# A decoder layer on one core: later value batches, other queues for the first loads, and causal masks on VectorE

## The diff under test

Three parts. The value batches of VectorE's steps come 19 steps behind their scores, not 13, and none later than the last of ScalarE's. The causal mask leaves TensorE: VectorE multiplies the diagonal blocks of the exponentials by ones and zeros, six calls (eight blocks) a pair, woven between the key splits. And the first loads change queues and order: the two biases go first on ScalarE's queue, with the context behind them; the queries of self-attention and the loads needed late go over GpSimd's queue; the head selector is turned by TensorE rather than loaded transposed.

```diff
-SHARED_LAG = 13
+SHARED_LAG = 19
...
-        due = lambda p, b: p * self.n + b[-1] + (SHARED_LAG if b[-1] in self.shared else lag)
+        self.diagonals = [(s, [q[3] for q in self.steps[s] if causal and q[2] == q[0] * P]) for s in range(self.n)]
+        self.diagonals = [d for d in self.diagonals if d[1]]
+        due = lambda p, b: min(p * self.n + b[-1] + (SHARED_LAG if b[-1] in self.shared else lag), PAIRS * self.n + lag)
...
-                diagonal = [q for q in pl.steps[s] if pl.causal and q[2] == q[0] * P]
-                for a in range(2):
-                    for i, (kt, x, q0, at) in enumerate(diagonal):
-                        pe.matmul(ps[:, 2 * (k % SLOTS) + a, at:at + P], identb[:, :], trib[:, :],
-                                  start=i == 0, stop=False, skip_group_check=True)
...
-                                         qs[rows, p, q0:q0 + m], start=not diagonal, stop=True, skip_group_check=True)
+                                         qs[rows, p, q0:q0 + m], start=True, stop=True, skip_group_check=True)
...
+                if pl.causal:
+                    pe.wait_ge(sem(n + "_masked"), pl.masked(p, steps[-1]))
...
+        def mask_diagonal(dve, pl, p, i):
+            n = pl.name
+            s, columns = pl.diagonals[i]
+            dve.wait_ge(sem(n + "_exped"), p * pl.n + s + 1)
+            for at in columns:
+                block = ring[:, (p * pl.n + s) % RING, :].rearrange("p (a n) -> p a n", a=2)[:, :, at:at + P]
+                last = dve.tensor_tensor(block, block, bass.AP(keep, 0, [[P, P], [0, 2], [1, P]]), ALU.mult)
+            last.then_inc(sem(n + "_masked"), 1)
...
             load_keys(sp, SELF, 0)
-            queries_sp(sp, "self")
...
             ld(w["q1"][:, :], A["w_q1"], "ld_q1")
-            for n in ("q1", "k1"):
-                ld(bcol[n][:, :], A["b_" + n], "ld_bcol")
...
                 pool.memset(vx[pl.name][:, :, :, HD:VW], 1.0).then_inc(sem("v_ones"), 1)
+            queries_sp(pool, "self")
+            (the ten loads "ld_late", moved here from ScalarE's queue)
...
                     bounds_pe(pe, "self")
+                    pe.wait_ge(sem("self_q_ready"), 1)
+                    pe.transpose(ps[0:H, 0, 0:P], hblk[:, :], ident[:, :]).then_inc(sem("hsel_turned"), 1)
...
             ld = lambda dst, src, s: act.dma_start(dst, src).then_inc(sem(s), 16)
+            for n in ("q1", "k1"):
+                ld(bcol[n][:, :], A["b_" + n], "ld_bcol")
             ld(w["k1"][:, :], A["w_k1"], "ld_k1")
+            act.wait_ge(sem("ld_bcol"), 32)
             for i in range(0, len(CH), LOADED):
...
-            act.dma_start(hsel[:, :], bass.AP(A["c_hblk"].tensor, 0, [[1, H], [H, P]]), allow_slow_non_contiguous=True)\
-                .then_inc(sem("ld_late"), 16)
...
             for p in range(PAIRS):
...
+                mask_diagonal(dve, SELF, p, 0)
+                if p >= 1:
+                    evict(dve, SELF, p - 1)
+                if p >= 2:
                     dve.wait_ge(sem("k_stored"), 48 * (p - 1))
                 ch.link(dve.tensor_copy(parts[0], src))
+                mask_diagonal(dve, SELF, p, 1)
                 ch.link(dve.tensor_tensor(kp_tmp, src, parts[0], ALU.subtract))
+                mask_diagonal(dve, SELF, p, 2)
                 ch.link(dve.tensor_copy(parts[1], kp_tmp))
                 dve.tensor_tensor(parts[2], kp_tmp, parts[1], ALU.subtract).then_inc(sem("k_split"), 1)
                 dve.wait_ge(sem("k_split"), p + 1)
+                mask_diagonal(dve, SELF, p, 3)
+                mask_diagonal(dve, SELF, p, 4)
                 for i in range(2 * p + 2, min(2 * p + 4, 2 * PAIRS)):
                     extremum(i)
-                evict(dve, SELF, p)
+                mask_diagonal(dve, SELF, p, 5)
+            evict(dve, SELF, PAIRS - 1)
```

More of the change, by code:

```diff
@@ L111, in summed, with masked @@
         return max(self.counts[p, i] for i in range(len(self.batches)))
+    def masked(self, p, s):
+        return p * len(self.diagonals) + sum(d[0] <= s for d in self.diagonals)
     def wide(self, s):
@@ L186, in build @@
         trib = sb("trib", [P, P], BF16)
+        keep = sb("keep", [P, P])
         hblk = sb("hblk", [P, H])
@@ L784, in _ @@
                 pool.memset(vx[pl.name][:, :, :, HD:VW], 1.0).then_inc(sem("v_ones"), 1)
+            queries_sp(pool, "self")
+            ld(mk[:, :], A["mask"][0, :].rearrange("(p j) -> p j", p=P), "ld_late")
+            ld(xn[:, :, :], A["x"][0].rearrange("(t p) c -> p t c", p=P), "ld_late")
+            for n in ("o1", "q2", "o2"):
+                ld(w[n][:, :], A["w_" + n], "ld_late")
+            ld(bcol["q2"][:, :], A["b_q2"], "ld_late")
+            for n in ("o1", "o2"):
+                ld(brow[n][:, :], bass.AP(A["b_" + n].tensor, 0, [[0, P], [1, D]]), "ld_late")
+            ld(wg[:, :], A["wg"], "ld_late")
+            ld(tri8[:, :, :], bass.AP(A["c_tri8"].tensor, 0, [[0, P], [E, E], [1, E]]), "ld_late")
             for p in range(PAIRS):
@@ L850, in _ @@
             pe.wait_ge(sem("self_shift"), 1)
+            pe.wait_ge(sem("hsel_set"), 1)
             scores_and_values(pe, SELF)
-            pe.wait_ge(sem("ld_late"), 16 * 11)
+            pe.wait_ge(sem("ld_late"), 16 * 10)
             spread_pe(pe, "self")
@@ L935, in _ @@
                 ld(ctxT[:, c:c + m], A["ctxT"][:, c:c + m], f"ld_ctx{i // LOADED}")
-            act.wait_ge(sem("ld_bcol"), 32)
             act.wait_ge(sem("self_kv_projected"), 1)
@@ L948, in _ @@
                     .then_inc(sem("k_evicted"), 1)
[L950 to L957, removed]
-            act.dma_start(hsel[:, :], bass.AP(A["c_hblk"].tensor, 0, [[1, H], [H, P]]), allow_slow_non_contiguous=True)\
-                .then_inc(sem("ld_late"), 16)
-            ld(tri8[:, :, :], bass.AP(A["c_tri8"].tensor, 0, [[0, P], [E, E], [1, E]]), "ld_late")
             exponentials(act, SELF)
@@ L1003, in _ @@
             dve.wait_ge(sem("ld_const"), 64)
+            ch.link(dve.tensor_scalar(keep[:, :], trib[:, :], 0.0, None, ALU.is_equal))
             bound_keys_dve(dve, ch, "self")
             shift_dve(dve, "self")
+            dve.wait_ge(sem("hsel_turned"), 1)
+            dve.tensor_copy(hsel[:, :], ps[0:H, 0, 0:P]).then_inc(sem("hsel_set"), 1)
             by_head = lambda v: v.rearrange("p (t h d) -> p t h d", h=H, d=HD)
@@ L1033, in _ @@
                     .then_inc(sem("cross_v_ready"), 1)
-            dve.wait_ge(sem("ld_late"), 16 * 11)
+            dve.wait_ge(sem("ld_late"), 16 * 10)
             ch.link(dve.tensor_scalar(mku[:, :], mk[:, :], MASKED, None, ALU.mult))
@@ L1042, in _ @@
                     dve.wait_ge(sem("ctx_v_projected"), len(CH))
-                elif p >= 2:
+                mask_diagonal(dve, SELF, p, 0)
+                if p >= 1:
+                    evict(dve, SELF, p - 1)
+                if p >= 2:
                     dve.wait_ge(sem("k_stored"), 48 * (p - 1))
                 ch.link(dve.tensor_copy(parts[0], src))
+                mask_diagonal(dve, SELF, p, 1)
                 ch.link(dve.tensor_tensor(kp_tmp, src, parts[0], ALU.subtract))
+                mask_diagonal(dve, SELF, p, 2)
                 ch.link(dve.tensor_copy(parts[1], kp_tmp))
```

## The program it belongs to

```python
def attention(q, k, v, mask):                 # 16 heads of 8
    return softmax(q @ k.T / sqrt(8) + mask) @ v

x = layernorm(x + attention(x wq, x wk, x wv, causal) @ wo + bo)          # 1024 x 1024
x = layernorm(x + attention(x Wq, ctx Wk, ctx Wv, mask * -1e9) @ Wo + bo) # 1024 x 6404
router = x @ Wg                               # top 2 of 8, softmax over the two
h = silu(x @ W1) * (x @ W2)                   # per expert, and once shared
x = layernorm(x + sum_e(w_e * h_e @ W3_e) + hs @ Ws3)
```

## Where the time went without the edit

| | before |
|---|---|
| median of three runs | 1024.44 us |
| profiled execution | 1027.01 us, span 1025.2 us |
| TensorE busy | 901.1 us (88%) |
| ScalarE busy | 811.0 us (79%) |
| VectorE busy | 794.8 us (78%) |
| GpSimd busy | 63.7 us (6%) |
| first score of self-attention | 48.3 us |
| last value batch of self-attention ends | 139.0 us |
| first score of cross-attention | 177.0 us |
| last value batch of cross-attention ends | 902.9 us |
| chain that ended last | PE 46%, ACT 31%, issue 11%, DVE 5%, DMA 4% |

### Profiler output for the unedited kernel

The page is one execution under the profiler, slowest core; times in us unless marked ns, Lnnn a source line. Parts: engine busy times, 40 slices in busy tenths (PEclk is TensorE's granted clock), DMA queues, the critical chain, the costliest instruction groups (busy, mean ns, idle before and its releaser), DMA issues.

```text
span 1025.2 us, 15410 instructions
## 1 busy us (share of the span) xinstructions
PE 901.1 (88%) x6022; PEld 219.9 (21%) x6022; DVE 794.8 (78%) x963; ACT 811.0 (79%) x890; POOL 63.7 (6%) x108
## 2 busy tenths in 40 slices
PE   6899964999999999999999999999999999937996
PEld 3522222111111111111111111111111111104442
DVE  5745468779788989888888888888988888856455
ACT  3278832999999999999999999999999999911221
POOL 3011200000000000000000000000000000000000
PEclk9999985899999999999999999999999999967998
DMA  5743423811221131122112212211311111130900
GB/s 205 122 125 107 142 75 86 215 40 33 72 63 33 36 90 57 33 67 67 33 33 85 65 33 65 57 44 33 100 47 36 33 36 50 33 110 7 222 0 20
DMA packets 28271, 72.00 MB, mean 70 GB/s; under 512 B 9930, under 2 KB 13770, under 8 KB 26900
## 3 DMA queue, kind: packets, MB, share of 16 engines
q0 software_dynamic: 7872, 40.59, 13.1%
q1 hardware_dynamic: 15012, 25.99, 9.9%
q10 hardware_dynamic: 5312, 4.41, 1.5%
HBM read 58.41 MB, written 11.38 MB: 68 GB/s over the span
## 4 chain that ended last, share of the span: by engine, by line
PE 46%; ACT 31%; issue 11%; DVE 5%; DMA 4%; SPq 2%; ACTq 0%; DVEq 0%
ACT ring L316 31%; PE ps L286 18%; PE ps L258 18%; PE ps L892 4%; PE ps L903 2%; DVE dens L506 1%; PE ps L252 1%; DMA b_k<-in_b_k 1%; DMA kst_self<-kscr_self 1%; DMA dens<-oev 1%; SPq L482 1%; SPq L355 1%; PE ps L524 1%; DVE xn L551 0%; PE ps L516 0%
## 5 line engine op out<-in xcount | busy, mean ns | idle before, releaser
L316 ACT ACTIVATE ring<-ps 128x1024 f32<-128x1024 f32 (+1 forms) x832 | 769.7, 1057 | 64.2 <-PE ps L258 63.7
L286 PE MATMUL ps<-ring,vx_cross 128*9 128x512 f32 x3008 | 394.4, 596 | 0.5 <-ACT ring L316 0.5
L258 PE MATMUL ps<-region_q,region_k 52*128 52x512 bf16 x1632 | 299.9, 388 | 60.9 <-ACT ring L316 18.1
L258 PEld LDWEIGHTS ps<-region_q,region_k 52*128 52x128 bf16 x1632 | 71.8, 93 | 499.9 <-ACT ring L316 448.9
L334 DVE SCALAR_TENSOR_TENSOR lane<-lane,region_q 128x1024 f32<-128x1024 f32 x129 | 158.0, 1225 | 4.4
L324 DVE TENSOR_SCALAR region_q<-ps 128x1024 int32<-128x1024 f32 x64 | 78.4, 1225 | 85.5 <-PE ps L258 85.5
L334 DVE SCALAR_TENSOR_TENSOR bound_queries<-bound_queries,region_q 128x1024 f32<-128x1024 f32 x63 | 77.2, 1225 | 2.2
L286 PEld LDWEIGHTS ps<-ring,vx_cross 128*9 128x9 f32 x3008 | 44.8, 88 | 96.8 <-issue 81.1
L981 ACT ACTIVATE ring<-ps 128x512 f32<-128x512 f32 (+1 forms) x28 | 16.6, 596 | 52.9 <-PE ps L892 52.9
L892 PE MATMUL ps<-xT,region_m 128*128 128x512 f32 (+1 forms) x112 | 54.2, 609 | 1.3 <-DVE wT L1159 1.3
L286 PE MATMUL ps<-ring,vx_self 128*9 128x512 f32 (+3 forms) x384 | 55.4, 494 | 0.0
(11 more groups left out here) (154 smaller groups left out, 566.1 us busy)
## 6 DMA issues: line engine op xcount, KB each, us to landing
kst_self<-in_mask POOLq DMA_DIRECT2D x32, 400.5 KB, 3.5
yn<-in_mask POOLq DMA_DIRECT2D x24, 400.5 KB, 3.5
kscr_cross<-region_k POOLq DMA_DIRECT2D x24, 204.0 KB, 3.4
region_k<-kscr_cross SPq DMA_DIRECT2D x16, 306.0 KB
kTscr<-region_m POOLq DMA_DIRECT2D x8, 408.0 KB, 4.6
region_k<-kscr_cross SPq DMA_DIRECT2D x16, 204.0 KB
region_m<-in_mask POOLq DMA_DIRECT2D x1, 3202.0 KB, 19.1
yn<-in_mask POOLq DMA_DIRECT2D x8, 398.5 KB, 5.9
```

Of the source, the lines that this page charges most:

```text
L258: last = pe.matmul(ps[:, 2 * (k % SLOTS) + a, at:at + m], kst[n][rows, (p % 2) * pl.width + kt * P:(p % 2) * pl.width + (kt + 1) * P], qs[ ...
L286: ins = pe.matmul(ps[row:row + VW, 6 + p % 2, q0 - x * BANK:BANK], head, weights, start=piece == first if not pl.causal else kt == 0, stop ...
L316: act.activation(out, banks, ACT.Exp).then_inc(exped, 1)
```

## Timing with the edit

Run time went down by 3.2%.

The changed kernel takes 991.67 us (median of four runs, 990.34 to 993.27) against 1024.79 us for the kernel before (1023.2 to 1025.67): ratio 0.9679, 95% interval 0.9656 to 0.9702.

What follows compares the result with a forecast made beforehand. It took TensorE as never idle in self-attention, with ScalarE's exponentials next, and ScalarE as waiting on scores in cross-attention. Masks 9, start 2.5, keys 2 and cross-attention 8 us off 1024.4 gave 1003 us, range 992 to 1014.

Steps and rivals of the forecast that it cites:

- Cross-attention: VectorE's value batches at 13 steps idle ScalarE 0.87 us twice a pair; 19 steps save 14 us at most, 8 counted.
- That the later batches end no wait for data: In cross-attention no wait of TensorE on VectorE's lanes appears, so a later value batch ends no wait for data.
- Masks moved from TensorE to VectorE: In self-attention, removing TensorE's mask matmuls saves 1.1 us a pair, about 9 us over eight pairs.
- The caution against the full 1.9 us: Mask matmuls cost 1.9 us a pair, but VectorE now works in order between exponentials and value batches: 1.1 counted.
- Late loads: Way to a slower kernel: behind GpSimd's queries they hold VectorE's first mask; with 11.5 us pairs, some 1028 us; slower 0.03.
- Start: With the bias first on its queue, VectorE's query work ends before the keys come, bounds come sooner: about 2.5 us saved.
- Keys of the second pair: Pair 1's scores waited 1.97 us for keys SyncE issued behind the queries; GpSimd taking the queries saves about 2 us.

## Looking back

### Why the prediction was right in its direction and wrong in its size

**Cross-attention: the mechanism was right, its size was forecast at a third of the measured one (8 against 24 us); this is the step that failed.** The forecast was that a value batch of VectorE, 13 steps behind its scores, falls on the step of VectorE's next score and starves ScalarE, and that 19 steps would end this. It priced only the two of four batches a pair that also met one of ScalarE's batches, at 0.87 us each, 14 us at most, and then counted 8 us of it without a reason from a row. In the trace with 13 steps all four batches of a pair make ScalarE wait: 0.87 + 0.87 + 0.67 + 0.54 = 2.95 us a pair, 23.6 us over eight pairs. This is the main cause of the measured outcome: putting only this constant back to 13 took 23.2 us from the gain (1014.89 against 991.67 us), and changing only it in the kernel before gave 23.9 us (1000.95 against 1024.86 us). Meeting one of ScalarE's batches was the wrong condition: with 19 steps that still happens twice a pair, and ScalarE, at 192 exponentials in a row, shows no gap. With 13, 19 and 26 steps alike, the gaps came where a VectorE score stood on the batch's step or on the one before, and nowhere else in the pairs read from the timelines. The sum was in front of the forecaster: ScalarE's waits on scores between 200 and 900 us added up to 22.8 us before. The right question was which of these would stay, and counting the gaps of one pair gives the answer: six gaps, 2.95 us, make 23.6 us over eight pairs, so none would.

**That the later batches end no wait for data: right.** With 26 steps the batches again fall on VectorE's scores or one step behind them, as with 13, and their data are much older; the kernel took 1017.19 us, and six gaps a pair of the same sizes came back. The place of the batch in TensorE's program costs the time, not the age of its data. The Trainium skill ("Perfetto Trace Analysis", section "Optimization Strategy") reads a repeating gap on the engine that should be saturated as a possible sign of too few buffers. Here the same number of buffers gave 22.8 us of gaps or none, depending on where TensorE's extra work lay; more buffers were not tried.

**Masks moved from TensorE to VectorE: 1.1 us a pair forecast, 1.35 us measured.** Self-attention's pairs went from 10.81 to 9.46 us, and with only the masks put back on TensorE they took 10.81 us again. VectorE's multiply was estimated at 0.4 us and took 0.42 us, and its in-order work kept pace: what it idled ahead of evictions fell from 33.6 to 7.6 us in seven pairs. The caution against the full 1.9 us was right: 10.81 - 1.9 is less than the 9.1 us of ScalarE's exponentials a pair. What keeps a pair above 9.1 us was not tested.

**Late loads: named as a danger, left out of the sum, and it came true in part.** In the changed kernel the late loads come on GpSimd's queue, behind the queries of self-attention. VectorE waits for the last of them before its first mask, and TensorE's first value batch waits for that mask. With only the masks put back on TensorE the first eviction came 13.6 us after the first score, and the pairs behind it took 9 us longer in all; with the masks on VectorE it came after 18.3 us. These 4.75 us are why self-attention as a whole gave 7.8 us where 9 for the masks and 2 for the keys had been forecast.

**Start: about right.** With the biases first on ScalarE's queue 2.5 us were forecast, and 3.2 us measured at the first score. One trace of each kernel leaves some play: with the old queues the first score came at 48.3 us, and at 47.6 us in the kernel before with only the lag changed; with the new ones at 44.1 to 45.1 us in four kernels. VectorE's first query work came 5.5 us earlier, but TensorE then waited 2.34 us, until 15.12 us, for the last bias of SyncE's queue, which landed 9.2 us after its issue. The Trainium skill says that transfers from all queues share the same 16 DMA engines and interleave ("DMA: Bandwidth & Descriptors", section "Issuing engines are not separate DMA queues"); this fits: the load was issued at 5.94 us on SyncE, while ScalarE's queue issued the context from 5.52 us.

**Keys of the second pair: the wait is gone, its size is open.** The 1.97 us wait was to end when GpSimd took the queries, and it did. With everything but the masks changed, the first eviction came 13.6 us after the first score, against 17.1 us before: 3.6 us, where 2 had been forecast. But in the kernel before with only the lag changed, and so the old queues, TensorE did not wait for these keys either, and the eviction came after 15.0 us. So between 1.4 and 3.6 us of it can belong to the queues; no run here changed them alone.

The sum was thus 1003 us by forecast. With cross-attention at 24 instead of 8 it would have been 987 us; the 4.75 us lost at the first pair are about the difference to 991.67 us.

### What to carry to other kernels

When two engines share the scores of a third that works in order, look at where the extra work lies in that third engine's program, not only at whether its data are ready: keep it away from the steps whose results go elsewhere; here half-way between two of them was enough. That was tried at one place only, 19 steps. Read the size from the trace by counting every gap of one period of the engine that should be busy; if the gaps add up to the waits of the whole stage, that sum is what moving the work can give. And when work moves to an engine that works in order, look at what this engine waits for ahead of the first piece: here a load that was needed for nothing urgent cost half of what moving the masks brought.

### What the runs showed of the hardware

TensorE's granted clock fell during the stop at the first pair of self-attention, where the first value batch waited for the first mask. The windows view of the changed kernel, 46 to 58 us (length, busy us and instructions of TensorE's matmuls and weight loads, VectorE, ScalarE and GpSimd, then the granted clock as a share of 2.4 GHz, the third number from the end):

```profile
46.00:52.00 6.00, 1.12 (x8) 0.30 (x8) 0.78 (x4) 4.73 (x6) 0.00 (x0) 0.86 0.27 58
52.00:58.00 6.00, 5.34 (x32) 0.86 (x36) 5.15 (x10) 2.28 (x3) 0.86 (x2) 0.57 0.00 1
```

TensorE was busy 1.12 of the first 6 us and idled 4.02 us before 52.66 us. In windows of 1 us the clock was 1.00 until 50 us, 0.64 in the next and 0.50, the lower level of 1.2 GHz, from 51 to 57 us: the first value batch, of eight matmuls, took 1.90 us. With only the masks put back on TensorE, where it was never stopped there, the granted clock was 1.00 from 40 to 58 us and that batch took 1.05 us. So the pause was followed by work at half the clock, which cost time of its own. But such a dip also came without a stop: in the kernel before with only the lag changed to 19 steps, TensorE was never idle for more than 0.7 us between 45 and 55 us, and yet its clock was 0.50 from 51 to 53 us and the same batch took 1.89 us.

The load of the head selector, 16 x 128 elements taken one by one across rows, took 13.8 us to land before. Turned by TensorE instead it takes 0.27 us of matmul and 0.27 us of copy, and ScalarE's DMA queue went from 5312 to 1200 packets. Ten other loads left this queue as well; of the packets of 4 bytes it had 2528 before and 464 after, and 2048 of them, one for each element, fit this load. This agrees with the Trainium skill ("DMA: Bandwidth & Descriptors", section "Rules for kernel authors"), by which a transfer with a strided last dimension becomes one descriptor for each element. No run here changed this load alone.
